# Key and value projections of the next batch at fifteen spread steps, and half of the query projections in the first unit

**Trace summary.** How to read it: one execution, slowest core, us unless ns; L and a number is a source line. 1 busy time by engine, 2 the same in 40 slices (tenths; PEclk the granted TensorE clock), 3 DMA queues, 4 the chain that set the end, 5 groups by cost and what they waited for, 6 DMA issues and landing times.

```text
span 383.1 us, 8928 instructions; the slowest of 8 cores (378.2 to 383.1 us)
## 1 busy us (share of the span) xinstructions
PE 359.2 (94%) x3416; PEld 316.6 (83%) x3416; DVE 268.7 (70%) x695; ACT 226.8 (59%) x560; POOL 79.3 (21%) x129
## 2 busy tenths in 40 slices
PE   1999898999979999999998999999999999999997
PEld 0899567987769887699876887788889999999996
DVE  5736895767857678775878766557625879998871
ACT  3632686527785367863575746664844697666560
POOL 3350266202480222812124010100000000000000
PEclk9988999999999999999999999999999999999999
DMA  6947696431643305524059033600603966654000
GB/s 185 322 180 261 253 270 227 166 122 65 193 175 131 130 3 197 233 87 173 3 219 373 8 105 118 226 3 0 217 8 116 317 220 217 219 193 148 1 3 27
DMA packets 25818, 58.54 MB, mean 153 GB/s; under 512 B 4144, under 2 KB 16560, under 8 KB 25648
## 3 DMA queue, kind: packets, MB, share of 16 engines
q1 hardware_dynamic: 25072, 57.57, 43.6%
q10 hardware_dynamic: 704, 0.40, 0.4%
HBM read 38.01 MB, written 0.26 MB: 100 GB/s over the span
## 4 chain that ended last, share of the span: by engine, by line
PE 75%; SPq 7%; DMA 7%; DVE 4%; issue 3%; ACT 2%; POOL 0%; ACTq 0%; DVEq 0%; POOLq 0%
PE bank L364 17%; PE bank L1450 10%; PE bank L1411 10%; PE bank L415 8%; DMA stack<-KT_low 6%; SPq L266 6%; PE bank L435 5%; PE bank L908 5%; PE bank L973 4%; PE bank L401 3%; PE bank L389 2%; PE bank L1393 2%; PE bank L935 2%; SPq L255 2%; PE bank L1433 2%
## 5 line engine op out<-in xcount | busy, mean ns | idle before, releaser
L666 DVE CUSTOM_DVE_ANT_0 probs<-bank,bias 128x400 f32<-128x400 f32 (+2 forms) x128 | 70.8, 570 | 28.5 <-PE bank L401 27.1
L572 ACT ACTIVATE probs<-probs,neg_max 128x802 f32<-128x802 f32 x64 | 61.7, 965 | 23.4 <-DVE neg_max L671 23.3
L415 PE MATMUL bank<-ident,probs 128*128 128x128 f32 (+1 forms) x416 | 65.8, 280 | 2.5 <-ACT probs L572 2.5
L415 PEld LDWEIGHTS bank<-ident,probs 128*128 128x128 f32 (+1 forms) x416 | 46.7, 140 | 14.3 <-issue 7.7
L401 PE MATMUL bank<-stack,QS 128*128 128x400 f32 (+1 forms) x128 | 45.3, 389 | 4.0 <-DVE top L666 3.3
L540 ACT COPY PT<-bank 128x512 f32<-128x512 f32 x64 | 33.6, 525 | 23.5 <-PE bank L415 22.9
L435 PE MATMUL bank<-PT,V 128*32 128x128 f32 (+1 forms) x832 | 37.8, 280 | 2.5 <-ACT PT L540 2.5
L540 DVE COPY PT<-bank 128x512 f32<-128x512 f32 x48 | 32.9, 686 | 7.0 <-PE bank L415 6.9
L324 POOL TENSOR_TENSOR QS<-queries,pairmask 128x128 fp32r<-128x128 f32 x32 | 14.4, 472 | 108.6 <-PE bank L401 107.9
L435 PEld LDWEIGHTS bank<-PT,V 128*32 128x32 f32 (+1 forms) x832 | 20.3, 108 | 17.3 <-issue 12.3
L1491 ACT ACTIVATE h_raw<-bank,b 128x256 f32<-128x256 f32 x56 | 25.3, 541 | 15.4 <-PE bank L1411 15.4
(11 more groups left out here) (150 smaller groups left out, 856.7 us busy)
## 6 DMA issues: line engine op xcount, KB each, us to landing
raw_w<-in_w SPq DMA_DIRECT2D x16, 1024.0 KB, 7.0
stack<-KT_high SPq DMA_DIRECT2D x64, 200.2 KB, 2.4
stack<-KT_low SPq DMA_DIRECT2D x32, 200.2 KB, 2.4
bias<-in_bias SPq DMA_DIRECT2D x8, 800.5 KB, 10.8
raw_c<-in_ctxT SPq DMA_DIRECT2D x8, 401.0 KB, 6.4
raw_c<-in_ctxT SPq DMA_DIRECT2D x8, 400.0 KB, 7.6
a_wo<-in_a_wo SPq DMA_DIRECT2D x1, 2048.0 KB, 10.5
a_wq<-in_a_wq SPq DMA_DIRECT2D x1, 1536.0 KB, 8.9
```

Source lines behind the costliest of these rows:

```text
L415: last = nc.tensor.transpose(turn_bank[r][0:n, (t % 2) * D + i * P:(t % 2) * D + (i + 1) * P], probs[a % 2][:, i, t * P:t * P + n], ident[ ...
L572: nc.scalar.activation(probs[r][:, i, at:to], probs[r][:, i, at:to], ACT.Exp, bias=neg_max[r][:, i:i + 1], accum_out=total[r][:, i, half:h ...
L666: nc.vector.tensor_tensor_reduce(probs[r][:, i, at:at + n], score_bank[m % 2][:, 0:n], bias[:, 2 * a + i, at:at + n], 1.0, LOWEST, ALU.add ...
```

**Starting point.**

| | before |
|---|---|
| median of 3 runs | 382.93 us |
| profiled execution | 384.87 us |
| its span, slowest core (core 3) | 383.1 us |
| spans of the 8 cores | 378.2 to 383.1 us |
| PE busy | 359.2 us (94%) |
| DVE busy | 268.7 us (70%) |
| ACT busy | 226.8 us (59%) |
| POOL busy | 79.3 us (21%) |
| mean granted TensorE clock, cores 0 to 3 / 4 to 7 | 0.993 / 0.999 |

**Reference program.**

```python
def _L0_xattn_ref(inputs_q, inputs_kv, bias, wq, bq, wk, bk, wv, bv, wo, bo):
    q = jnp.einsum('bld,dhk->blhk', inputs_q, wq) + bq
    k = jnp.einsum('bld,dhk->blhk', inputs_kv, wk) + bk
    v = jnp.einsum('bld,dhk->blhk', inputs_kv, wv) + bv
    q = q / jnp.sqrt(jnp.asarray(HEAD_DIM, dtype=q.dtype))
    logits = jnp.einsum('bqhd,bkhd->bhqk', q, k)
    logits = logits + bias.astype(logits.dtype)
    attn = jax.nn.softmax(logits, axis=-1)
    ctx = jnp.einsum('bhqk,bkhd->bqhd', attn, v)
    out = jnp.einsum('bqhd,hdf->bqf', ctx, wo) + bo
    return out

x = x + _L0_xattn_ref(_layernorm(x, axis=-1), ctx_1024, fside_1x16xSxS2_0, ...)   # x: (32, 64, 256), ctx: (32, 1601, 256), 16 heads of 16
x = x + _L0_attn_ref(_layernorm(x, axis=-1), ...)
x = x + _L0_ffn_ref(_layernorm(x, axis=-1), ...)
```

**Patch.** The 15 projections of the next batch stood in the 15 steps from step 10 on, keys first; now they stand in steps 5, 6, 8, 9, 11, 12, 14, 15, 16, 18, 19, 21, 22, 24 and 25 of the batch's 28 steps, in the order v0 to v2, four keys, v3 to v6, four keys. The context of the next batch is loaded, cast and subtracted in two halves, each a few steps earlier, the first half's load ahead of two units' stack transfers. The queries of pairs 4 to 7 move from between the first keys of batch 0 to steps 0 and 3 of the first unit, into the projection banks. In the start VectorE makes all four low parts of the context (GpSimd made the last) and keeps the low parts of the first two keys before it splits `wv`. `SUMS_AT`, the step in which VectorE adds up and inverts the sums of a unit, goes from 1 to 5.

```diff
--- before.py
+++ after.py
@@ -44,16 +44,19 @@
 NEAR = {0: [3, 4], 1: [5], 2: [6], 3: [7]}
 FAR = {5: [0, 1], 6: [2]}
 EXP_AT = {1: (0, 0), 2: (0, 1), 4: (1, 0), 5: (1, 1)}
-C_AT = {(0, 6): 0, (1, 0): 1, (1, 1): 2, (1, 2): 3}
+C_AT = {(0, 0): 0, (0, 3): 1, (0, 6): 2, (1, 0): 3}

 PROJECTIONS = [("k", 0, j) for j in range(NCOL)] + [("v", f) for f in range(TB)] + [("k", 1, j) for j in range(NCOL)]
-PROJECT_FROM = TB + 3
-PROJECT_AT = dict(zip([divmod(PROJECT_FROM + n, TB) for n in range(len(PROJECTIONS))], PROJECTIONS))
+NEXT_PROJECTIONS = ([("v", f) for f in range(3)] + [("k", 0, j) for j in range(NCOL)] + [("v", f) for f in range(3, TB)]
+                    + [("k", 1, j) for j in range(NCOL)])
+PROJECT_STEPS = [5, 6, 8, 9, 11, 12, 14, 15, 16, 18, 19, 21, 22, 24, 25]
+PROJECT_AT = dict(zip([divmod(n, TB) for n in PROJECT_STEPS], NEXT_PROJECTIONS))

 FIRST_AT = {f: [2 * (f - 4), 2 * (f - 4) + 1] for f in range(4, 4 + NCOL)}
 FIRST_EXP_AT = {6: [(0, 0), (0, 1)], 9: [(1, 0)], 10: [(1, 1)]}
 SECOND_AT = HALVES[1][0] // P // 2
-SUMS_AT, FOLD_AT, CT_AT = 1, 3, 5
+QUERIES_AT = {(0, 0): [4, 5], (0, 3): [6, 7]}
+SUMS_AT, FOLD_AT, CT_AT = 5, 3, 5


 NH, KV, DH = 32, 4, 64
@@ -175,7 +178,8 @@
     total = [sb(late, f"total{r}", [P, 2, 2]) for r in range(2)]
     inverse = [sb(late, f"inverse{r}", [P, 2]) for r in range(2)]
     stats, mv, std = sb(late, "q_stats", [P, NT, 6]), sb(late, "q_mv", [P, NT, 2]), sb(late, "q_std", [P, NT])
-    wq, wq_wide = sb(keep.starting, "wq", [P, KC, D]), sb(Region(probs_at, keep.late.end), "wq_wide", [P, KC, QH * D])
+    wq = sb(keep.starting, "wq", [P, KC, D])
+    wq_wide = [sb(where, f"wq_wide{r}", [P, KC, QH * D // 2]) for r, where in enumerate((Region(probs_at, keep.late.end), keep.starting))]
     xn, xnT = sb(keep.starting, "q_xn", [P, NT, D]), sb(keep.starting, "q_xnT", [P, KC, TOK])

     score_bank, turn_bank, proj_bank, out_bank = bank[0:2], bank[2:4], bank[4:6], bank[6:8]
@@ -204,7 +208,7 @@

     ONE, TWO = 1, 2
     STACK_PARTS = 3
-    QUERIES_FIRST, QUERIES_AFTER = 4, {1: [4, 5], 3: [6, 7]}
+    QUERIES_FIRST = NPAIR // 2
     FULL = 16 * STACK_PARTS

     def turn_of(b, a, f):
@@ -220,7 +224,7 @@
         return (b * KC + c) * NCOL + j

     def before_projection(b, event):
-        return b * len(PROJECTIONS) + PROJECTIONS.index(event)
+        return b * len(PROJECTIONS) + (NEXT_PROJECTIONS if b else PROJECTIONS).index(event)

     def projected(b, event):

@@ -230,7 +234,7 @@
         return proj_bank[before_projection(b, event) % 2]

     def queries_to(p):
-        return (turn_bank + score_bank)[p // 2][:, (p % 2) * TOK:(p % 2 + 1) * TOK]
+        return (turn_bank + proj_bank)[p // 2][:, (p % 2) * TOK:(p % 2 + 1) * TOK]

     def before_group(a, f):
         return (a, f - 1) if f else (a - 1, TB - 1)
@@ -247,11 +251,11 @@
     def sync(sp, meanwhile):
         chunked = lambda ap: ap.rearrange("(k p) n -> p k n", p=P)

-        def load_context(b):
+        def load_context(b, half):
             if b:

-                sp.wait_ge(p_filled, len(PROJECTIONS) * b)
-            for i, (k, cols) in enumerate(PARTS):
+                sp.wait_ge(p_filled, projected(b - 1, ("k", KC - 1, NCOL // 2 * (half + 1) - 1)))
+            for i, (k, cols) in list(enumerate(PARTS))[half * KC:(half + 1) * KC]:
                 sp.dma_start(raw_c[:, k, cols], dram["ctxT"][b, k, :, cols]).then_inc(c_loaded[i], 16)

         def stack_keys(u, i):
@@ -273,7 +277,8 @@
         sp.dma_start(x_all[:, :, :], dram["x"].rearrange("(t p) d -> p t d", p=P)).then_inc(x_loaded, 16)
         sp.dma_start(ident[:, :], dram["ident"]).then_inc(ident_loaded, 16)
         sp.dma_start(raw_wk[:, :, :], chunked(dram["wk"])).then_inc(wk_loaded, 16)
-        load_context(0)
+        load_context(0, 0)
+        load_context(0, 1)
         sp.dma_start(raw_wv[:, :, :], chunked(dram["wv"])).then_inc(wv_loaded, 16)
         load_bias(0)
         load_bias(1)
@@ -288,10 +293,12 @@
         load_bias(4)
         load_bias(5)
         for u in range(2, NU):
+            if u % NQ == 2 and u // NQ + 1 < B:
+                load_context(u // NQ + 1, 0)
             for i in range(2):
                 stack_keys(u, i)
             if u % NQ == 2 and u // NQ + 1 < B:
-                load_context(u // NQ + 1)
+                load_context(u // NQ + 1, 1)
             if u == 3:
                 load_bias(6)
                 load_bias(7)
@@ -299,9 +306,9 @@

     def gpsimd(pool):
         def context_low(b, i):
-            if b and i == 0:
-
-                pool.wait_ge(qs_ready, 2 * unit(b, 0))
+            if b and i % KC == 0:
+
+                pool.wait_ge(qs_ready, 2 * unit(b, 0) - (2 if i == 0 else 0))
             k, cols = PARTS[i]
             pool.wait_ge(c_high, 2 * KC * b + i + 1)
             nc.gpsimd.tensor_tensor(cT[1][:, k, cols], raw_c[:, k, cols], cT[0][:, k, cols].bitcast(F32),
@@ -317,7 +324,7 @@
             if b == 0:
                 pool.wait_ge(q_kept, 2 * a + 2)

-            pool.wait_ge(c_ready, 2 * KC * (b + 1))
+            pool.wait_ge(c_ready, 2 * KC * (b + 1) + (KC if a == NQ - 1 and b + 1 < B else 0))
             if u:
                 pool.wait_ge(qs_ready, 2 * u)
             for i in range(2):
@@ -336,8 +343,6 @@
         pool.wait_ge(stack_zeroed, 1)
         layer_norm_root(pool, nc, std, keep.minus_half, chain, std_ready)

-        pool.wait_ge(c_ready, 2 * KC - 1)
-        context_low(0, 2 * KC - 1)
         pool.wait_ge(mask_loaded, 16)
         stack_queries(0, 0)
         stack_queries(0, 1)
@@ -349,11 +354,13 @@
                                 bo_x[:, :].rearrange("p (a n) -> p a n", a=1).to_broadcast([P, NT, D]), ALU.add).then_inc(keep.bo_added, 1)
         for b in range(B):
             stack_queries(b, 2)
+            if b + 1 < B:
+                for i in range(KC):
+                    context_low(b + 1, i)
             stack_queries(b, 3)
             if b + 1 < B:
-                for i in range(2 * KC):
+                for i in range(KC, 2 * KC):
                     context_low(b + 1, i)
-            if b + 1 < B:
                 stack_queries(b + 1, 0)
                 stack_queries(b + 1, 1)

@@ -366,12 +373,15 @@

         def project(b, event):
             n = before_projection(b, event)
-            if event in (PROJECTIONS[0], PROJECTIONS[NCOL // 2]):
-
-                pe.wait_ge(c_ready, 2 * KC * b + KC * (1 + PROJECTIONS.index(event) // 2))
+            if event == (NEXT_PROJECTIONS if b else PROJECTIONS)[0]:
+                pe.wait_ge(c_ready, 2 * KC * b + KC)
+            if event == ("k", 0, NCOL // 2):
+                pe.wait_ge(c_ready, 2 * KC * (b + 1))
             if n >= 2:

                 pe.wait_ge(p_kept, n - 1)
+            if n in (len(PROJECTIONS), len(PROJECTIONS) + 1):
+                pe.wait_ge(q_kept, NPAIR)
             to = bank_of(b, event)
             if event[0] == "k":
                 c, (at, n) = event[1], COLS[event[2]]
@@ -385,8 +395,12 @@

         def project_queries(p):

+            r, at = divmod(p, QUERIES_FIRST)
+            if p == QUERIES_FIRST:
+                pe.wait_ge(wq_spread, 2 * KC)
+                pe.wait_ge(p_kept, len(PROJECTIONS))
             for k in range(KC):
-                last = nc.tensor.matmul(queries_to(p), wq_wide[:, k, p * P:(p + 1) * P], xnT[:, k, :],
+                last = nc.tensor.matmul(queries_to(p), wq_wide[r][:, k, at * P:(at + 1) * P], xnT[:, k, :],
                                         start=(k == 0), stop=(k == KC - 1))
             last.then_inc(q_filled, 1)

@@ -467,6 +481,8 @@
             u = unit(b, a)
             if f == CT_AT and u and a == 0:
                 turn_heads(b - 1)
+            for p in QUERIES_AT.get((a, f), []) if b == 0 else []:
+                project_queries(p)
             if b + 1 < B and (a, f) in PROJECT_AT:
                 project(b + 1, PROJECT_AT[a, f])
             if b + 1 == B:
@@ -504,13 +520,11 @@
         pe.wait_ge(w_step, 2)
         for event in PROJECTIONS[:NCOL]:
             project(0, event)
-            for p in QUERIES_AFTER.get(event[2], []):
-                project_queries(p)
         pe.wait_ge(w_step, 4)
         for f, event in enumerate(PROJECTIONS[NCOL:]):
             project(0, event)
             if f == min(FIRST_AT):
-                pe.wait_ge(q_kept, NPAIR)
+                pe.wait_ge(q_kept, QUERIES_FIRST)
             for m in FIRST_AT.get(f, []):
                 piece(0, 0, m)

@@ -591,6 +605,8 @@
                     keep_product((u - 1) // NQ, (u - 1) % NQ)
                 if u + 1 < NU and f in EXP_AT:
                     exponentials(*after(b, a), *EXP_AT[f])
+                for p in QUERIES_AT.get((a, f), []) if b == 0 else []:
+                    keep_queries(p)
                 if b + 1 < B and (a, f) in C_AT:
                     context_high(b + 1, C_AT[a, f])
                 if b + 1 < B and PROJECT_AT.get((a, f), "v")[0] == "k":
@@ -605,9 +621,10 @@
```

(16 more changed lines are left out.)

**Outcome.** Change in run time: +0.66%.

The changed kernel takes 385.96 us (median; 383.85 us at the lowest) beside 383.09 us of the kernel before, measured again with it: the ratio is 1.0066, with a 95% interval of 1.0042 to 1.0089. It is slower by about 2.5 us; 379.0 us were forecast. A few executions in which the cores of a die ran at a much lower clock are left out of this ratio.

What follows compares the result with a forecast made beforehand. The prediction took TensorE to bound the middle of the kernel. From 382.9 us it subtracted 3.9 us of idle time and 0.0 us for start and moved queries: 379.0 us, 376.3 to 382.0 in 8 of 10 cases.

Steps and rivals of the forecast that it cites:

- The change takes nothing off TensorE; only idle time can be won: Middle of the kernel: TensorE, busy all 25.00 us from 65 to 90 us, keeps its work; only its idle time can shrink.
- The idle time to be won: Around each batch's first units, 45 to 165 us: 60% of TensorE's 6.65 us idle would be won, 3.9 us.
- the transfer of the spread keys: Batch's first key: the stack transfer still reading old keys, a 1.32 us ScalarE wait, should have landed when it is kept.
- The start's gain: Start: queries 4 to 7 leave, two keys precede the wv split; values begin near 20.8, not 23.72 us: 2.9 us won.
- Net about zero: Start and first unit: 2.9 us won, against 3.8 us of moved query matmuls of which waits absorb about 0.9.
- The rival that was named: Step 5's values await GpSimd, step 0's cast delays turned probabilities: 1.5 us in three batches, 384.5 us; slower 0.07.

**Why the prediction was wrong.**

The main cause: in the first unit (four heads of the first batch, worked off in 7 steps) the moved queries meet the context casts that the spread steps put there. TensorE projects the queries in steps 0 and 3; ScalarE, in order, idles 3.64 and 1.44 us for them, keeps them (0.84 us each time), makes the early casts (0.86 us each), and then comes late with the copy of the turned probabilities and with the exponentials. So TensorE waits 1.01 and 1.47 us for ScalarE on the slowest core (0.64 to 1.51 and 1.46 to 1.48 us on all eight), and 0.35 us for GpSimd, whose low part of the context comes after the cast. With the 3.8 us of the moved matmuls the stretch that holds the first unit and one set of 15 projections (from the 9th to the 41st of VectorE's pieces of logits) takes 53.1 us at full clock, where the median core took 48.9 us before.

What shows it: with the queries alone put back into the start the kernel took 381.95 us, 0.9983 of before (0.9964 to 1.0002), where the whole change has 1.0066 (1.0042 to 1.0089). With the queries moved and VectorE's new order in the start, but everything else as before, it took 1.0011 (0.9995 to 1.0027), and the stretch 51.4 us. With the queries moved and only the first batch's casts and projections put back it took 1.0028 (0.9998 to 1.0059), and the stretch 51.7 us. Neither part alone slows the kernel measurably; together they do.

A second part of the loss goes with the clock: more cores than before lost it for 3.4 us, and the slowest of eight pays for that. Its size is below.

Point by point:

- "The change takes nothing off TensorE; only idle time can be won" held: its busy time was 359.2 us before and 360.4 us after, on the slowest core of each profile.
- The idle time to be won was mis-sized. The forecast took 6.65 us between 45 and 165 us, from the slowest core, and counted on 60% of it, 3.9 us. But that core was an unlucky one: another core of the same execution was idle there for 3.55 us. After the change TensorE still idles 0.8 us in a batch, and at its best it had idled 1.2 us before. The two later batches with spread steps take 48.3 us each on every core of the profile, where they took 48.5 us at best before, and 49.1 us or more in 7 of 16 cases. So the term measured 0.2 to 2.3 us for a batch and 1.3 us in the two together, in the mean of eight cores. In the first batch it measured nothing: 49.1 us with the queries put back into the start, 48.9 us before. There only the two cores that neither waited long for the context's DMA nor lost clock took 47.6 us.
- That the transfer of the spread keys would no longer hold the next batch's first key was right: ScalarE now waits for that key's own projection (1.94 us), where it had waited 1.32 us for the transfer.
- The start's gain was right in its mechanism and too large in size. The forecast had the value projections begin 2.9 us earlier, at 20.8 us. They began at 20.89 us on one core, but in the mean of eight cores 2.3 us earlier than before (21.3 and 23.6 us), and at equal clock the start became about 2 us shorter. A part of the 2.9 us came from a lower clock: the second eight query matmuls took 2.27 us, in a stretch with a granted clock of 0.81, where eight took 1.89 us at full clock. The cast of wv took 0.58 us where it had taken 2.12 us beside GpSimd's low part of the context, which VectorE now makes itself. That cast did not decide the start: on two cores it had taken 0.43 us or less before, and their values began at 23.5 and 22.9 us. The Trainium skill, page "SBUF — State Buffer", section "Who interferes with whom", says that a cast in a two-port mode and a GpSimd instruction contend, and that the one that issues first keeps the other out until it ends; the trace agrees: the slow cast began 0.09 us after GpSimd's 1.92 us subtraction and ended 0.29 us after it. On all six cores whose cast began beside that subtraction it ended 0.28 or 0.29 us behind it, and lasted 0.48 to 2.12 us.
- "Net about zero" for the moved queries is the step that failed. It set 2.9 us won in the start against 3.8 us of matmuls less 0.9 us absorbed, 2.9 us, in the first unit. In the old schedule that return was nearly right (2.5 us were measured). In the new one the same stretch grew by 4.3 us at full clock against the median core before, and the start gave only 2 us: 2.3 us lost in place of nothing. The forecast followed TensorE's list alone and not ScalarE's, in which the kept queries stand ahead of the casts and exponentials.
- The rival that was named, casts in step 0 and a late low part in step 5, had the right mechanism and 384.5 us against 386.0. That the number is near is in part luck: it was placed in every batch, and the later batches show no loss. It bites only in the first unit, where the queries come on top, and it was given too small a chance.
- The clock was left out. Half of the profile's cores fell to a granted clock of 0.50 for 3.4 us, each of the four at most 1.0 us after the wait of 0.35 us in step 5; the other four had nearly the same waits and kept it. The slowest core fell once more at 217.7 us, far behind the first unit, after VectorE had waited 2.66 us for a DMA of the next stage. The Trainium skill, page "TensorE: Matmul & The Clock Gate", section "What's actually happening", calls the half-rate state 1.2 GHz; the granted 0.50 agrees. Over the timed executions 61 of 136 cores showed a lower mean clock, before 33 of 168. A core without it became 1.8 us slower (378.8 to 380.6 us), the slowest of the eight 3.0 us (381.2 to 384.1 us). The difference, about 1.2 us, is an estimate of what the clock cost. It may be more: in 16 of 17 executions the slowest core was one that had lost clock (before in 10 of 21), and the slowest of those that had kept it became only 0.8 us slower (380.8 to 381.6 us).
- Added up, as an estimate: the idle time gave 1.3 us in place of 3.9, the start and the moved queries together cost 2.3 us in place of nothing, and 1.2 to 2.2 us went with the clock. That is 6.1 to 7.1 us of the 7.0 us between 379.0 and 386.0 us. None of the three alone would have turned the forecast gain into the measured loss.

How firmly: that the two parts together make the loss is shown by undoing each. With the first batch's casts and projections put back the time (1.0028) is not clear of the whole change's interval, but the stretch is, 51.7 us on all eight cores against 53.1 us at least. That ScalarE's order is the path is shown in part: with the queries kept one step later there, the waits for the turned probabilities and the exponentials were gone on the two cores that kept their clock, the stretch fell from 53.1 to 51.7 us, and such cores span 378.9 instead of 380.6 us. But these are the cores whose data had come earliest, and that kernel took 387.87 us, 1.0131 of before. Its ScalarE ran into the context's DMA (2.0 to 5.6 us of waiting on the eight cores), and three cores in five lost clock; how its loss splits between the two was not measured. Not tried apart were the early casts and the early value projections, nor the later step of VectorE's sums and the new order of the context loads. What makes a core lose its clock is not settled either: the two kernels with the longest waits in the first unit lost it most often, but no run varied the clock by itself.

**What to carry to other kernels.**

Work moved into a stretch where TensorE idles has to be followed through the list of every engine that handles its result: an early wait there delays all that stands behind it, and two moves that leave the time unchanged alone can meet on the same step. Taking one wait off such a list can uncover the next: here the one for the context's data. Size the idle time that can be won from several cores, since the slowest one is the one with the extra waits. With eight cores and the slowest as metric, count also how often a core loses its clock.

**What the runs showed of the hardware that was not expected.**

- The clock in the start. Before, cores 0 to 3 were granted 0.81 for 15.1 us from 19 or 20 us on, cores 4 and 5 for 5.1 us, and cores 6 and 7 not at all. The first row below is core 3 before, the second core 0 of the changed kernel in the same window. In none of the five other kernels' profiles did a core show this. It looks like a matter of that one execution and not of the kernel: 15.1 us at 0.81 gave a mean clock of 0.992 or 0.993 and 5.1 us one of 0.997, and none of the 288 cores in 36 timed executions of the kernel before has any of these (they have 0.991, 0.994 to 0.996, 0.999 or 1.000). The forecast read its rows of the start from such a core.

```profile
20.00:35.00 15.00, 15.00 (x99) 14.63 (x99) 6.54 (x13) 2.21 (x5) 4.78 (x9) 0.81 0.55 200
```

```profile
20.00:35.00 15.00, 14.23 (x101) 12.89 (x100) 9.43 (x24) 3.33 (x8) 3.77 (x7) 1.00 0.63 228
```

- A short fall of the clock costs about the work that it takes away: 3.4 us at half rate are 1.7 us of work, and on the two cores whose waits in the first unit were those of the full-clock cores the stretch with a fall was 1.6 us longer. On the other two it was 1.9 and 2.4 us longer, but TensorE had also waited 0.4 and 0.9 us longer there for the turned probabilities.
